# Two graph layers in two f32r parts on eight cores: a projection in two passes, one leading transfer, diagonal blocks placed by transfers, and another order for the last pair

## The chip, the cores and the metric

One Trainium2 chip; the program runs on all 8 cores, one graph on each, without any traffic between them. The metric is the device time of the slowest core in microseconds; lower is better.

## What is computed

For each of 8 graphs (1024 nodes, 256 features), in f32, cut to what matters:

```python
def _layernorm(x, eps=1e-05): ...                    # over the features

def layer0(x, adj, W):                               # W: (256, 512)
    deg = adj.sum(-1, keepdims=True)
    agg = einsum('bij,bjf->bif', adj, x) / maximum(deg, 1e-6)
    return relu(einsum('bnf,of->bno', concatenate([x, agg], 2), W))

def layer1(X, A, kernel, bias):
    Ah = A + eye(1024)
    dh = rsqrt(Ah.sum(-1))
    return relu(einsum('bnm,bmf,fc->bnc', dh[:, :, None] * Ah * dh[:, None, :], X, kernel) + bias)

x = _layernorm(x + layer0(x, adj, W))
x = _layernorm(x + layer1(x, adj, kernel, bias))
```

## The kernel before, in words

The nodes of a graph are 8 tiles of 128. Every operand of a product is kept as two f32r parts, hi (rounded) and lo (what rounding left), and each product is three matmuls: hi hi, hi lo, lo hi. ScalarE rounds (L215), VectorE subtracts (`minus`, L320). All matmuls are one line, L566, so groups are told apart by their tiles. The engines' programs are written out by hand, each a list in program order with semaphores between them; the order in an engine's list is the order of its work.

Stage 1, projection. For each tile t, bank t gets x[t] times W in 512 columns: the first 256 are y = x W2' (the half of W that acts on the aggregate), the last 256 are x W1'. Features come in two halves f of 128, so a tile takes 2 x 3 matmuls of 512 columns, 48 in all, tile by tile. Ahead of them TensorE runs 14 products on a tile of ones (`keep_busy(WARM)`), and 10 more (`FILL`) inside `first_products`, between the first two products and those that need the second half of W. SP issues, in this order (L155 on): w half 0, tile 0 of x transposed, w half 1, tile 1, three pairs of tiles, adjacency tiles 0 to 3, half of x, adjacency tiles 4 to 7, the other half, k, bias.

Stage 2, aggregation. `read_y(t)` on ScalarE reads y_hi and then x W1 (into x1) out of bank t; `lower_y(t)` on VectorE waits for both and forms y_lo. `round_adj(t)` and `lower_adj(t)` form the two parts of the adjacency tile t. `aggregate(t)` takes 24 matmuls of about 256 columns (8 source tiles j, three parts) into bank t, in the place where the projection stood, with the row sums as an extra column. For t = 0 it waits before each j for `y_lo_done`.

GpSimd makes the diagonal blocks of A + I for layer 1: after `aggregate(t)` it writes the rounded block and its rest straight into adj_hi and adj_lo (L204, L207, L209). Between tiles 0 and 1 it also computes k_lo (L202), for which it waits until k has come and ScalarE has rounded it.

Stage 3, first norm, two tiles at a time: `residual0(q)` on VectorE, a root on ScalarE, `inverse_roots0(q)` on VectorE, `norm0(q)` on ScalarE (both tiles normalised, L240, then both scaled and rounded to x1s_hi, L244), `lower_x1s(q)` on VectorE (L392). VectorE starts the next pair's residual before `lower_x1s` of this one.

Stage 4, gather: adj times x1s, transposed, in three pieces of 512, 256 and 256 columns, two feature halves f each. In piece 0 source tiles 0 to 5 are taken tile by tile, f = 0 and 1 together; then, after both tiles 6 and 7 are ready, f = 0 takes 6 and 7, then f = 1. `project1` multiplies the gathered pieces with k, and a second residual and norm end in four outputs, the last of them in two transfers. `project1` of tiles 0 to 3 stands behind source tile 2 of piece 1 and waits for k_lo and both gath_lo of piece 0.

```python
            pe.wait_ge(x1s_lo_done, T)
            pe.wait_ge(diag_done, T)
            for f in range(FT):
                for j in range(T - 2, T):
                    gather(0, f, j)
```

Of the kernel before, what the change touches and what calls it, by code (L numbers as in the profile page):

```python
# [4 lines left out]
F32 = mybir.dt.float32  # L5
# [5 lines left out]
P = 128  # L11
B, N, F = 8, 1024, 256
T = N // P
# [5 lines left out]
XT_GROUPS = ((0, 1), (1, 2), (2, 4), (4, 6), (6, 8))  # L19
WARM = 14  # L20
FILL = 10
# [5 lines left out]
def gnn_two_layers(nc, adjT, x, xT_first, xT_pairs, w, k, bias, out, out_last):  # L27
# [7 lines left out]
    with ctx:  # L35
# [10 lines left out]
        diag = sb("adj_diag", [P, T, P])  # L46
        ident = sb("ident", [P, P])
        xt_raw = sb("xt_raw", [P, T, FT, P], F32, LINE)
        xt_hi = sb("xt_hi", [P, T, FT, P], F32R, LINE)
        xt_lo = sb("xt_lo", [P, T, FT, P], F32R, LINE)  # L50

        w_raw = sb("w_raw", [P, FT, 2 * F])
# [44 lines left out]
        w_loaded = [sem(f"w_loaded{f}") for f in range(FT)]  # L97
        xt_loaded = [sem(f"xt_loaded{g}") for g in range(len(XT_GROUPS))]
# [7 lines left out]
        xt_hi_dve, xt_hi_act, xt_lo_done = sem("xt_hi_dve"), sem("xt_hi_act"), sem("xt_lo_done")  # L106
        y_done, y_lo_done, xw1_out = sem("y_done"), sem("y_lo_done"), sem("xw1_out")
        adj_hi_done, adj_lo_done = sem("adj_hi_done"), sem("adj_lo_done")
# [5 lines left out]
        x1_done, x1s_hi_done, x1s_lo_done = sem("x1_done"), sem("x1s_hi_done"), sem("x1s_lo_done")  # L114
        diag_sum, diag_hi_done, diag_done = sem("diag_sum"), sem("diag_hi_done"), sem("diag_done")
# [34 lines left out]

        @block.sync
        def _(sp):
            def load_xt(g):
                t0, t1 = XT_GROUPS[g]
                source = xT_first[g] if g < 2 else xT_pairs[g - 2]  # L155
                sp.dma_start(xt_raw[:, t0:t1], source).then_inc(xt_loaded[g], 16)
# [7 lines left out]
            def load_w(f):  # L164
                sp.dma_start(w_raw[:, f], w[f]).then_inc(w_loaded[f], 16)

            load_w(0)
            load_xt(0)
            load_w(1)
            for g in range(1, len(XT_GROUPS)):  # L170
                load_xt(g)
# [19 lines left out]
        def _(pool):  # L191
# [7 lines left out]
            for t in range(T):  # L199
                if t == 1:  # L200
                    pool.wait_ge(k_hi_done, 1)
                    nc.gpsimd.tensor_tensor(k_lo[:], k_raw[:], k_hi[:].bitcast(F32), ALU.subtract).then_inc(k_lo_done, 1)  # L202
# [6 lines left out]
                nc.gpsimd.tensor_tensor(a_lo[:, t, cols(t)], diag[:, t], a_hi[:, t, cols(t)].bitcast(F32),  # L209
# [3 lines left out]
        def _(act):  # L213
# [3 lines left out]
            def round_xt(g):  # L217
                t0, t1 = XT_GROUPS[g]
                act.wait_ge(xt_loaded[g], 16)
                copy(xt_hi[:, t0:t1], xt_raw[:, t0:t1]).then_inc(xt_hi_act, 1)  # L220

            def read_y(t):

                act.wait_ge(y_done, t + 1)
                copy(y_hi[:, t, 0:F], banks[:, t, 0:F])
                copy(x1[:, t], banks[:, t, F:2 * F]).then_inc(xw1_out, 1)
# [5 lines left out]
            def root0(q):  # L232
                act.wait_ge(var0_done, q + 1)
                nc.scalar.activation(s[:, 2 * q:2 * q + 2], v[:, 2 * q:2 * q + 2], ACT.Sqrt,
                                     scale=0.25).then_inc(root0_done, 1)

            def norm0(q):
                act.wait_ge(nb_done, q + 1)
                for t in (2 * q, 2 * q + 1):
                    nc.scalar.activation(x1[:, t], x1[:, t], ACT.Identity, scale=inv[:, t, 1:2],  # L240
                                         bias=nb[:, t:t + 1]).then_inc(x1_done, 1)
                for t in (2 * q, 2 * q + 1):
# [30 lines left out]
            for f in range(FT):  # L273
                act.wait_ge(w_loaded[f], 16)
                copy(w_hi[:, f, 0:F], w_raw[:, f, 0:F]).then_inc(w2_hi_done, 1)
            for g in range(1, len(XT_GROUPS)):
                round_xt(g)
                if g >= 3:
                    read_y(g - 3)
            read_y(2)  # L280
            read_y(3)
            for t in range(TH, T - 1):
                round_adj(t - TH)
                read_y(t)
            read_y(T - 1)
            for t in range(TH - 1, T):
# [3 lines left out]
            for q in range(T // 2):  # L290
                root0(q)
                norm0(q)
# [25 lines left out]
        def _(dve):  # L318
# [3 lines left out]
            def lower_xt(g):  # L322
                t0, t1 = XT_GROUPS[g]
                minus(xt_lo[:, t0:t1], xt_raw[:, t0:t1], xt_hi[:, t0:t1]).then_inc(xt_lo_done, 1)

            def round_w1(f):
                dve.wait_ge(w_loaded[f], 16)
                nc.vector.tensor_copy(w_hi[:, f, F:2 * F], w_raw[:, f, F:2 * F]).then_inc(w1_hi_done, 1)

            def lower_w(f):  # L330
                dve.wait_ge(w2_hi_done, f + 1)
                dve.wait_ge(w1_hi_done, f + 1)
                minus(w_lo[:, f], w_raw[:, f], w_hi[:, f]).then_inc(w_lo_done, 1)
# [410 lines left out]
```

## Time and profile before

| | us |
|---|---|
| time, median of 3 runs (lowest, highest) | 78.87 (78.62, 79.23) |
| the profiled execution, its own time | 79.3 |
| its span, slowest core (core 2); all cores | 77.5; 75.4 to 77.5 |
| busy: TensorE, VectorE, ScalarE, GpSimd | 69.1, 55.1, 34.7, 16.1 |
| transfers | 8.33 MB, done by about 27 except the outputs |

The span runs from the first to the last instruction of the core; the time holds 1.8 us more. Rows of a timeline give the start and the length of an instruction, or of several of a kind in a row (x14), and in brackets how long the engine had been idle and what ended it. Matmuls overlap, so their pace is the distance of their starts, not their length.

### The profile page before, as it was taken

The page shows a single profiled execution, that of the slowest core. Times are in us where ns is not written, and L with a number is a line of the kernel's source. Part 1 is how long each engine was busy: PE and PEld are TensorE (multiplying, and loading weights), DVE is VectorE, ACT ScalarE, POOL GpSimd, SP SyncE. Part 2 cuts the span into 40 slices and gives each one's busy share as a digit, 9 for nine tenths or more (in the row PEclk, how much of TensorE's full clock was granted, in tenths as well). Part 3 has the DMA queues.
Part 4 walks back from the last instruction along what each step waited for, and adds up shares of the span by engine and source line. Part 5 has one row for each costly group of instructions (what it writes and reads, how often), then busy time and mean ns, then how long its engine had stood idle before and what let it go on. Part 6 is the DMA issues. An engine that isn't in the chain of part 4 may idle for free.

```text
span 77.5 us, 1294 instructions; the slowest of 8 cores (75.4 to 77.5 us)
## 1 busy us (share of the span) xinstructions
PE 69.1 (89%) x456; PEld 64.0 (83%) x456; DVE 55.1 (71%) x175; ACT 34.7 (45%) x74; POOL 16.1 (21%) x32
## 2 busy tenths in 40 slices
PE   3969999999999999999999999989999999997000
PEld 3959888888999999999999887768999999996000
DVE  1055828399798999999999999123359973886960
ACT  6024648798984631631181451904101182417650
POOL 3000001000048059989962200000000000000000
PEclk9999999999999999999999999999999999999965
DMA  0969999999999100000000000000000012020303
GB/s 19 281 119 295 321 294 311 326 361 353 330 342 314 62 4 0 0 0 8 0 0 0 0 0 0 0 0 0 0 8 0 4 40 95 25 110 0 135 4 135
DMA packets 3462, 8.33 MB, mean 108 GB/s; under 512 B 384, under 2 KB 1024, under 8 KB 3456
## 3 DMA queue, kind: packets, MB, share of 16 engines
q1 hardware_dynamic: 3456, 8.26, 32.9%
q8 instruction: 3, 0.05, 0.3%
q14 instruction: 3, 0.02, 0.1%
HBM read 7.21 MB, written 1.05 MB: 107 GB/s over the span
## 4 chain that ended last, share of the span: by engine, by line
PE 52%; DVE 30%; issue 5%; DMA 5%; ACT 4%; SPq 0%; ACTq 0%
PE banks L566 52%; DVE x L361 5%; DMA xt_raw<-xT_first 5%; DVE x1s_lo L392 4%; DVE stats L365 3%; DVE adj_lo L320 3%; DVE rs_value L370 2%; DVE neg_mean_rstd L386 2%; ACT x L240 1%; DVE rs_sum L382 1%; DVE moments L368 1%; DVE u L404 1%; DVE rs_corr L379 1%; DVE rs_inverse L384 1%; DVE x L356 1%
## 5 line engine op out<-in xcount | busy, mean ns | idle before, releaser
L566 PE MATMUL banks<-y_hi,adj_hi 128*128 128x258 f32 x64 | 18.1, 283 | 0.0
L566 PE MATMUL banks<-y_hi,adj_lo 128*128 128x258 f32 x64 | 18.0, 281 | 0.0
L566 PE MATMUL banks<-y_lo,adj_hi 128*128 128x256 f32 x64 | 18.0, 281 | 0.0
L566 PE MATMUL banks<-adj_hi,x1s_hi 128*128 128x256 f32 (+1 forms) x48 | 15.4, 322 | 0.3 <-DVE x1s_lo L392 0.3
L566 PE MATMUL banks<-adj_hi,x1s_lo 128*128 128x256 f32 (+1 forms) x48 | 15.3, 319 | 0.0
L566 PE MATMUL banks<-adj_lo,x1s_hi 128*128 128x256 f32 (+1 forms) x48 | 15.3, 319 | 0.0
L566 PEld LDWEIGHTS banks<-y_lo,adj_hi 128*128 128x128 f32 x64 | 12.1, 189 | 0.0
L566 PEld LDWEIGHTS banks<-y_hi,adj_hi 128*128 128x128 f32 x64 | 12.1, 189 | 0.0
L566 PEld LDWEIGHTS banks<-y_hi,adj_lo 128*128 128x128 f32 x64 | 12.1, 189 | 0.0
L320 DVE TENSOR_TENSOR adj_lo<-adj_raw,adj_hi 128x1024 fp32r<-128x1024 f32 x8 | 9.7, 1232 | 1.0 <-ACT adj_hi L215 1.0
L566 PEld LDWEIGHTS banks<-adj_hi,x1s_hi 128*128 128x128 f32 x48 | 9.0, 188 | 1.4 <-DVE x1s_lo L392 0.7
L566 PEld LDWEIGHTS banks<-adj_hi,x1s_lo 128*128 128x128 f32 x48 | 9.0, 188 | 0.7
L566 PEld LDWEIGHTS banks<-adj_lo,x1s_hi 128*128 128x128 f32 x48 | 9.0, 188 | 0.7
L215 ACT ACTIVATE adj_hi<-adj_raw 128x1024 fp32r<-128x1024 f32 x8 | 8.3, 1068 | 1.4 <-DMA adj_raw<-adjT 1.3
L204 POOL TENSOR_TENSOR adj_diag<-adj_raw,ident 128x128 f32<-128x128 f32 x8 | 6.2, 769 | 10.0 <-DMA adj_raw<-adjT 10.0
L240 ACT ACTIVATE x<-x,neg_mean_rstd,rs_inverse 128x256 f32<-128x256 f32 x8 | 4.4, 594 | 7.4 <-DVE neg_mean_rstd L386 7.4
L566 PE MATMUL banks<-w_hi,xt_hi 128*128 128x512 f32 x16 | 6.8, 434 | 0.6 <-DVE xt_hi L483 0.6
L566 PE MATMUL banks<-warm 128*128 128x256 f32 x24 | 5.7, 422 | 1.2 <-DVE warm L479 1.2
L566 PE MATMUL banks<-w_hi,xt_lo 128*128 128x512 f32 x16 | 6.6, 420 | 0.0
L566 PEld LDWEIGHTS banks<-warm 128*128 128x128 f32 x24 | 5.4, 329 | 1.3 <-DVE warm L479 1.2
L404 DVE SCALAR_TENSOR_TENSOR u<-banks,rs_inverse,bias_sb 128x256 f32<-128x256 f32 x8 | 3.7, 478 | 3.6 <-PE banks L566 3.6
L207 POOL CAST adj_hi<-adj_diag 128x128 fp32r<-128x128 f32 x8 | 3.4, 423 | 12.8 <-PE banks L566 12.4
(71 smaller groups left out, 117.7 us busy)
## 6 DMA issues: line engine op xcount, KB each, us to landing
adj_raw<-adjT SPq DMA_DIRECT2D x8, 512.0 KB, 11.4
x_sb<-x SPq DMA_DIRECT2D x2, 512.0 KB, 14.1
xt_raw<-xT_pairs SPq DMA_DIRECT2D x3, 256.0 KB, 5.7
out<-x SPq DMA_DIRECT2D x3, 256.0 KB, 2.0
w_raw<-w SPq DMA_DIRECT2D x2, 256.0 KB, 3.6
xt_raw<-xT_first SPq DMA_DIRECT2D x2, 128.0 KB, 4.3
k_raw<-k SPq DMA_DIRECT2D x1, 256.0 KB, 17.0
out_last<-x SPq DMA_DIRECT2D x2, 128.0 KB, 1.7
```

What stands on the lines that cost most here:

```text
L204: nc.gpsimd.tensor_tensor(diag[:, t], raw[:, t, t], ident[:], ALU.add).then_inc(diag_sum, 1)
L207: nc.gpsimd.tensor_copy(a_hi[:, t, cols(t)], diag[:, t]).then_inc(diag_hi_done, 1)
L215: return nc.scalar.activation(o, i, ACT.Copy)
L240: nc.scalar.activation(x1[:, t], x1[:, t], ACT.Identity, scale=inv[:, t, 1:2], bias=nb[:, t:t + 1]).then_inc(x1_done, 1)
L320: return nc.vector.tensor_tensor(o, a, hi.bitcast(F32), ALU.subtract)
L361: nc.vector.scalar_tensor_tensor(x1[:, t], x1[:, t], 0.0, x_sb[:, t], ALU.max, ALU.add).then_inc(resid0_done, 1)
L365: nc.vector.bn_stats(stats[:, t], x1[:, t]).then_inc(stats0_done, 1)
L370: nc.vector.tensor_scalar(v[:, 2 * q:2 * q + 2, 1], moments[:, 2 * q:2 * q + 2, 1], LN_EPS, None, ALU.add).then_inc(var0_done, 1)
L386: nc.vector.scalar_tensor_tensor(nb[:, at], moments[:, at, 0], -1.0, inv[:, at, 1], ALU.mult, ALU.mult).then_inc(nb_done, 1)
L392: nc.vector.scalar_tensor_tensor(x1s_lo[:, t], x1[:, t], inv[:, t, 0:1], x1s_hi[:, t].bitcast(F32), ALU.mult, ALU.subtract).then_inc(x1s_l ...
L404: nc.vector.scalar_tensor_tensor(u1[:, t % 2], proj1_bank(t), inv[:, t, 0:1], bias_sb[:], ALU.mult, ALU.add).then_inc(u1_done, 1)
L566: return nc.tensor.matmul(o, stationary, moving, start=start, stop=stop)
```

## The change

- The projection is done in two passes over the tiles: all of feature half 0 (24 matmuls), then all of half 1 (24), which finishes tile after tile. x transposed is laid out by half, in groups (half, first tile, last tile + 1).
- The first group and w half 0 come in one transfer, `head`. Then: tiles 2 and 3 of half 0, tiles 4 to 7 of half 0, w half 1, tiles 0 to 3 and 4 to 7 of half 1, then as before. `WARM` is 24 and there are no fillers. All of xt_hi is rounded by ScalarE.
- ScalarE reads y_hi and x W1 in separate steps, in a new order; the second waits for `y_lo_done` of its tile, and the aggregation for it. VectorE waits for y_hi only, and makes both parts of adjacency tile 0.
- GpSimd writes the diagonal blocks to tiles of their own as soon as an adjacency tile is loaded, and SP places them by two transfers of 64 KB each into adj_hi and adj_lo, after `aggregate(t)`. k_lo goes from GpSimd to VectorE, behind the last x1s_lo.
- The degrees of two tiles are read in one instruction. In the last pair VectorE normalises, rounds and lowers tile 7, ScalarE does tile 6; piece 0 of the gather takes the tiles in the order 0 to 5, 7, 6, each with both halves f.

```diff
-XT_GROUPS = ((0, 1), (1, 2), (2, 4), (4, 6), (6, 8))
-WARM = 14
-FILL = 10
+XT_GROUPS = ((0, 0, 2), (0, 2, 4), (0, 4, 8), (1, 0, 4), (1, 4, 8))
+WARM = 24
+ROOT_GROUPS = ((0, 2), (2, 4), (4, 6), (6, 8))
+GATHER_ORDER = (0, 1, 2, 3, 4, 5, 7, 6)
...
+            sp.dma_start(head_raw[:], head).then_inc(head_loaded, 16)
+            load_xt(1)
+            load_xt(2)
+            sp.dma_start(w1_raw[:], w1).then_inc(w1_loaded, 16)
+            load_xt(3)
+            load_xt(4)
...
+            for t in range(T):
+                sp.wait_ge(diag_done, t + 1)
+                sp.wait_ge(agg_done, t + 1)
+                sp.dma_start(a_hi[:, t, cols(t)].bitcast(F32),
+                             diag_hi[:, t].bitcast(F32)).then_inc(diag_placed[t], 16)
+                sp.dma_start(a_lo[:, t, cols(t)].bitcast(F32),
+                             diag_lo[:, t].bitcast(F32)).then_inc(diag_placed[t], 16)
...
-                if t == 1:
-                    pool.wait_ge(k_hi_done, 1)
-                    nc.gpsimd.tensor_tensor(k_lo[:], k_raw[:], k_hi[:].bitcast(F32), ALU.subtract).then_inc(k_lo_done, 1)
                 pool.wait_ge(adj_loaded[t], 16)
                 nc.gpsimd.tensor_tensor(diag[:, t], raw[:, t, t], ident[:], ALU.add).then_inc(diag_sum, 1)
                 pool.wait_ge(diag_sum, t + 1)
-                pool.wait_ge(agg_done, t + 1)
-                nc.gpsimd.tensor_copy(a_hi[:, t, cols(t)], diag[:, t]).then_inc(diag_hi_done, 1)
+                nc.gpsimd.tensor_copy(diag_hi[:, t], diag[:, t]).then_inc(diag_hi_done, 1)
...
             nc.scalar.preload_act_table(ACT.Sqrt)
+            round_w2(0)
+            round_xt(0)
+            round_xt(1)
+            round_xt(2)
+            round_w2(1)
+            round_xt(3)
+            round_xt(4)
+            round_y(0)
+            round_y(1)
+            read_xw1(0)
+            round_y(2)
+            round_adj(1)
+            round_y(3)
+            round_y(4)
+            round_y(5)
+            read_xw1(1)
+            round_y(6)
+            round_y(7)
+            round_adj(2)
+            read_xw1(2)
+            read_xw1(3)
+            round_adj(3)
+            read_xw1(4)
+            read_xw1(5)
+            read_xw1(6)
+            read_xw1(7)
+            for t in range(TH, T):
                 round_adj(t)
...
+            def norm_last():
+                t = T - 1
+                dve.wait_ge(nb_done, len(ROOT_GROUPS))
+                nc.vector.tensor_scalar(x1[:, t], x1[:, t], inv[:, t, 1:2], nb[:, t:t + 1],
+                                        ALU.mult, ALU.add).then_inc(x1_last, 1)
+                dve.wait_ge(x1_last, 1)
+                nc.vector.tensor_scalar(x1s_hi[:, t], x1[:, t], inv[:, t, 0:1], None,
+                                        ALU.mult).then_inc(x1s_hi_last, 1)
+                dve.wait_ge(x1s_hi_last, 1)
...
             round_w1(0)
             lower_xt(0)
+            lower_w(0)
+            lower_xt(1)
+            lower_xt(2)
             round_w1(1)
+            lower_w(1)
+            lower_xt(3)
+            lower_xt(4)
+            dve.wait_ge(adj_loaded[0], 16)
+            nc.vector.tensor_copy(a_hi[:, :, cols(0)], raw[:, 0]).then_inc(adj_hi_first, 1)
+            lower_y(0)
+            lower_y(1)
+            lower_adj(0)
+            for t in range(2, 6):
                 lower_y(t)
+            lower_adj(1)
+            lower_y(6)
+            lower_y(7)
+            for t in range(2, 5):
+                lower_adj(t)
             residual0(0)
+            lower_adj(5)
             inverse_roots0(0)
+            lower_adj(6)
+            residual0(1)
+            lower_adj(7)
...
+            residual0(3)
+            lower_x1s(4)
+            lower_x1s(5)
+            inverse_roots0(3)
+            norm_last()
+            lower_x1s(7)
+            lower_x1s(6)
+            dve.wait_ge(k_hi_done, 1)
+            minus(k_lo[:], k_raw[:], k_hi[:]).then_inc(k_lo_done, 1)
...
+                for g in (1, 2):
+                    _, t0, t1 = XT_GROUPS[g]
+                    pe.wait_ge(xt_hi_done, g + 1)
+                    for t in range(t0, t1):
+                        part(t, xt_hi, w_hi, True)
+                        part(t, xt_hi, w_lo)
+                    pe.wait_ge(xt_lo_done, g + 1)
+                    for t in range(t0, t1):
+                        part(t, xt_lo, w_hi)
+            def second_half():
+                pe.wait_ge(w_lo_done, 2)
+                for g in (3, 4):
+                    _, t0, t1 = XT_GROUPS[g]
+                    pe.wait_ge(xt_lo_done, g + 1)
+                    for t in range(t0, t1):
+                        mm(banks[:, t], xt_hi[:, 1, t], w_hi[:, 1])
+                        mm(banks[:, t], xt_hi[:, 1, t], w_lo[:, 1])
+                        mm(banks[:, t], xt_lo[:, 1, t], w_hi[:, 1], stop=True).then_inc(y_done, 1)
             def aggregate(t):
-                pe.wait_ge(adj_hi_done, t + 1)
                 pe.wait_ge(adj_lo_done, t + 1)
+                pe.wait_ge(xw1_out, t + 1)
...
+            for i, j in enumerate(GATHER_ORDER):
+                pe.wait_ge(x1s_lo_done, i + 1)
+                pe.wait_ge(diag_placed[j], 32)
                 for f in range(FT):
                     gather(0, f, j)
```

## Rows read from the trace of the kernel before

**Rows 1.** the page, its head and first part: span, busy us and share

```profile
span 77.5 us, 1294 instructions; the slowest of 8 cores (75.4 to 77.5 us)
...
PE 69.1 (89%) x456; PEld 64.0 (83%) x456; DVE 55.1 (71%) x175; ACT 34.7 (45%) x74; POOL 16.1 (21%) x32
```

**Rows 2.** chain that ended last: start us, us, what

```profile
5.13 19.99 PE banks L566 x106
...
50.94 20.10 PE banks L566 x155
```

**Rows 3.** timeline of core 2 around the gather (start, us), TensorE, then VectorE

```profile
42.11 0.40 PE L566 MATMUL banks<-adj_hi,x1s_hi 128*128 128x512 f32 x1
...
50.27 0.40 PE L566 MATMUL banks<-adj_hi,x1s_lo 128*128 128x512 f32 x1
...
53.83 0.28 PE L566 MATMUL banks<-adj_hi,x1s_hi 128*128 128x256 f32 x1
...
43.62 0.15 DVE L349 TENSOR_SCALAR deg_c<-banks 128x1 f32<-128x1 f32 x1
...
46.67 0.87 DVE L392 SCALAR_TENSOR_TENSOR x1s_lo<-x,rs_inverse,x1s_hi 128x256 fp32r<-128x256 f32 x2
...
50.00 0.88 DVE L392 SCALAR_TENSOR_TENSOR x1s_lo<-x,rs_inverse,x1s_hi 128x256 fp32r<-128x256 f32 x2 [1.56 <-ACT x1s_hi L244]
```

**Rows 4.** timeline of core 2, TensorE, the first stage

```profile
1.19 3.35 PE L566 MATMUL banks<-warm 128*128 128x256 f32 x14 [1.19 <-DVE warm L479]
...
6.12 2.34 PE L566 MATMUL banks<-warm 128*128 128x256 f32 x10
...
9.11 0.72 PE L566 MATMUL banks<-w_hi,xt_hi 128*128 128x512 f32 x2
...
11.06 0.40 PE L566 MATMUL banks<-w_hi,xt_hi 128*128 128x512 f32 x1
...
19.23 0.28 PE L566 MATMUL banks<-y_hi,adj_hi 128*128 128x258 f32 x1
```

**Rows 5.** the same of core 1: fillers and the product behind them

```profile
5.25 2.27 PE L566 MATMUL banks<-warm 128*128 128x256 f32 x10
7.35 0.40 PE L566 MATMUL banks<-w_hi,xt_hi 128*128 128x512 f32 x1
```

**Rows 6.** timeline of core 2, ScalarE, VectorE, GpSimd: when loads land

```profile
8.77 0.63 ACT L215 ACTIVATE xt_hi<-xt_raw 128x512 fp32r<-128x512 f32 x1 [0.27 <-DMA xt_raw<-xT_pairs]
...
4.70 0.29 DVE L483 CAST xt_hi<-xt_raw 128x256 fp32r<-128x256 f32 x1 [0.49 <-DMA xt_raw<-xT_first]
...
5.77 0.29 DVE L328 CAST w_hi<-w_raw 128x256 fp32r<-128x256 f32 x1 [0.32 <-DMA w_raw<-w]
...
11.54 0.46 POOL L204 TENSOR_TENSOR adj_diag<-adj_raw,ident 128x128 f32<-128x128 f32 x1 [10.03 <-DMA adj_raw<-adjT]
```

**Rows 7.** the same, ScalarE and VectorE in the middle of the conversions

```profile
16.01 1.08 ACT L215 ACTIVATE adj_hi<-adj_raw 128x1024 fp32r<-128x1024 f32 x1
16.96 0.40 ACT L215 ACTIVATE y_hi<-banks 128x256 fp32r<-128x256 f32 x1
...
16.77 0.42 DVE L320 TENSOR_TENSOR y_lo<-banks,y_hi 128x256 fp32r<-128x256 f32 x1
```

**Rows 8.** the page, DMA issues: size, median us to landing

```profile
adj_raw<-adjT SPq DMA_DIRECT2D x8, 512.0 KB, 11.4
...
out<-x SPq DMA_DIRECT2D x3, 256.0 KB, 2.0
```

**Rows 9.** timeline of core 2, GpSimd, then VectorE, where they meet

```profile
27.92 1.30 POOL L202 TENSOR_TENSOR k_lo<-k_raw,k_hi 128x512 fp32r<-128x512 f32 x1 [2.94 <-ACT k_hi L215]
29.17 1.51 POOL L204 TENSOR_TENSOR adj_diag<-adj_raw,ident 128x128 f32<-128x128 f32 x1
...
28.00 1.24 DVE L370 TENSOR_SCALAR rs_value<-moments 128x2 f32<-128x2 f32 x1
29.15 1.21 DVE L320 TENSOR_TENSOR adj_lo<-adj_raw,adj_hi 128x1024 fp32r<-128x1024 f32 x1
```

More of the change, by code:

```diff
@@ L289, in _ @@
             copy(k_hi[:], k_raw[:]).then_inc(k_hi_done, 1)
-            for q in range(T // 2):
-                root0(q)
-                norm0(q)
+            for g in range(len(ROOT_GROUPS)):
+                root0(g)
+                norm0(g)
             for f in range(FT):
@@ L574, in project, with first_half, part @@
                 return last
-            def keep_busy(n):
-                for _ in range(n):
-                    mm(banks[:, 7, 0:F], warm[:, 0:P], warm[:], start=True, stop=True)
-            def first_products():
-                def part(t, f, left, right, last=False):
-                    return mm(banks[:, t], left[:, t, f], right[:, f], start=f == 0 and left is xt_hi and right is w_hi,
-                              stop=last)
+            def first_half():
+                def part(t, left, right, start=False):
+                    return mm(banks[:, t], left[:, 0, t], right[:, 0], start=start)
@@ L587, in first_products @@
                 pe.wait_ge(w2_hi_done, 1)
                 pe.wait_ge(w1_hi_done, 1)
-                pe.wait_ge(xt_hi_dve, 1)
-                part(0, 0, xt_hi, w_hi)
+                pe.wait_ge(xt_hi_done, 1)
+                for t in range(2):
+                    part(t, xt_hi, w_hi, True)
                 pe.wait_ge(xt_lo_done, 1)
-                part(0, 0, xt_lo, w_hi)
-                keep_busy(FILL)
-                pe.wait_ge(w2_hi_done, 2)
-                pe.wait_ge(w1_hi_done, 2)
-                part(0, 1, xt_hi, w_hi)
@@ L609, in first_products @@
-                part(1, 1, xt_hi, w_lo, True).then_inc(y_done, 1)
+                for t in range(2):
+                    part(t, xt_lo, w_hi)
+                pe.wait_ge(w_lo_done, 1)
+                for t in range(2):
+                    part(t, xt_hi, w_lo)
[3 more added lines that the diff above has]
+                    for t in range(t0, t1):
+                        part(t, xt_hi, w_hi, True)
+                        part(t, xt_hi, w_lo)
+                    pe.wait_ge(xt_lo_done, g + 1)
+                    for t in range(t0, t1):
+                        part(t, xt_lo, w_hi)
@@ L648, in _ @@
             pe.wait_ge(warm_ready, 1)
-            keep_busy(WARM)
-            first_products()
-            for g, (t0, t1) in enumerate(XT_GROUPS):
-                for t in range(max(t0, 2), t1):
-                    pe.wait_ge(xt_lo_done, g + 1)
-                    for f in range(FT):
-                        mm(banks[:, t], xt_hi[:, t, f], w_hi[:, f], start=f == 0)
-                        mm(banks[:, t], xt_hi[:, t, f], w_lo[:, f])
-                        last = mm(banks[:, t], xt_lo[:, t, f], w_hi[:, f], stop=f == FT - 1)
-                    last.then_inc(y_done, 1)
+            for _ in range(WARM):
+                mm(banks[:, 7, 0:F], warm[:, 0:P], warm[:], start=True, stop=True)
+            first_half()
+            second_half()
             pe.wait_ge(ones_ready, 1)
```

232 lines of the change are left out of this document (100 added, 132 removed).

## The prediction, made before the kernel was run

> **What bounds the kernel now.** I read the head of the page first. The slowest core, core 2, spans 77.5 us, the quickest 75.4. TensorE is busy for 89% of the span, VectorE for 71% [rows 1]. The chain of waits says where that binds: TensorE runs without a break from 5.13 us; the chain leaves it for VectorE from 25.1 us (5.13 + 19.99) on, and comes back at 50.94 [rows 2]. That VectorE stretch looks long but it is not what costs: TensorE worked under it all the time, and only where the chain comes back was it idle. In the gather matmuls begin every 0.233 us (35 steps from 42.11 to 50.27). The stretch of 48 from 42.11 should last 11.20 us and lasts 11.72 (to the 256-column product at 53.83), so the wait for the last two x1s_lo costs 0.52 us [rows 3]. So the bound is TensorE's own sequence. Its length splits in three: up to the first aggregation product at 19.23 us (call this A), from A to the first product of the gather's second piece at 53.83 us (34.60 us), and the tail to 77.5 us (23.67 us).
>
> Stage one has slack. Its 48 real products of 512 columns start every 0.227 us when the clock is high (36 of them from 11.06 to 19.23), so they need 10.90 us, but from the first at 5.13 to A it is 14.10 us [rows 4]. The other 3.2 us are ten filler products (2.14 us) and products at the low clock. Fillers of 256 columns start every 0.214 us, that is 1.2 GHz; 0.227 us for 512 columns is 2.4 GHz. Core 2 changes only around 9.4 us: two products from 9.11 take 0.28 us each, the next ones less [rows 4]. Core 1, which had no idle time ahead of its first product, changes near 7.3 us: ten fillers take 2.10 us, then the products come 0.24 us apart [rows 5]. Core 2 had stood idle 0.59 us before its first product (4.54 to 5.13).
>
> **The change part by part.**
> *Warm-up, fillers, one leading transfer.* 24 warm products from 1.19 us at 0.213 us end at 1.19 + 5.12 = 6.31 us if the clock stays low. The fillers go. The head transfer carries what two transfers brought by 4.70 us [rows 6]; in one, with one issue less, I take 4.5, and 5.2 as the late end. ScalarE rounds w2 and the first two tiles, 0.40 us each as a y_hi [rows 7], by 5.3. VectorE needs 0.29 for w1_hi, 0.42 for xt_lo and, by its double size, 0.8 at most for w_lo, and is done by 6.5. The first product needs 5.3, the fifth, 0.9 us behind it, needs w_lo: neither is late against 6.31. So there is no gap between warm and real work, nor fillers between real products. If the clock changes at R, each us before R does half its work: A = (R + 6.31)/2 + 10.90, on both sides of 6.31. I take R = 7.3, from core 1, because now no core should have a gap, and the slowest of eight counts: A = 17.7 us. With an early R of 5.7, my estimate of the other end (0.6 us after core 2's first product), A is 16.9; with R = 9.4, as core 2 had it, 18.75.
>
> *Are the operands there?* The bytes are the same in another order. Before, 384 KB were there at 4.70, 640 at 5.77, 1280 at 8.77 and 2048 at 11.54 [rows 6]. Between these points, tiles 2-3 (512 KB), 4-7 (768), w1 (1024) and the two second-half quads (1280, 1536) come at about 5.2, 6.4, 7.6, 8.8 and 9.7 us; each costs 0.63 us on ScalarE [rows 6] and some 0.8 on VectorE. The second pass starts at 17.7 - 5.45 = 12.3 us; its last quad is converted by 11.2. This is hidden.
>
> *Two passes give all results late.* y of tile t is ready at A - 0.68(7 - t), so all eight are read in five us instead of nine. ScalarE's order, with 0.40 us at most for a y_hi or an xw1 read, 0.95 for adj_hi [rows 7], has y_hi of tile 7 at A + 0.6. VectorE (0.42 for a y_lo, 1.21 for adj_lo, and for the adj_hi cast that it takes over 0.6, an estimate from 0.29 for a cast of 256 elements against 0.42 for a y_lo) [rows 6, 7, 9] finishes adj_lo 1 at A + 0.7 and y_lo 7 at A + 1.5. TensorE wants y_lo 7 after 21 products of 0.119 us (192 of them from 19.23 to 42.11, [rows 3, 4]), at A + 2.5, and adj_lo 1 at A + 2.9. Cover 1.0 us. The xw1 reads come later, the eighth at A + 3.3, wanted at A + 20. adj_lo 2 to 4 come at A + 2.8, 4.4 and 6.6 against 5.7, 8.6 and 11.4. Cost nil.
>
> *Diagonal blocks.* GpSimd now computes each block beside the loads and no longer waits for the aggregation. SP then issues 16 transfers of 64 KB, behind all loads and ahead of the three paired outputs. It waits first for tile 0's aggregation at A + 3, when nothing but loads is queued, and is through with tile 7 soon after A + 23. No transfer inside the chip is in this trace; the nearest are the outputs of 256 KB that land 2.0 us after issue, and the adjacency loads at 11.4 us, which is queueing behind others [rows 8]. I take 2.5 us; the last pair lands at A + 25.6, wanted at A + 31.3. Even at 8 us it is hidden; 11.4 us in an empty queue would cost 3. Nothing is gained on TensorE either.
>
> *VectorE's tail before the gather.* Before, the last residual starts at 43.62 = A + 24.4 and takes 3.05 us, two x1s_lo and the roots 1.77, then come 1.56 us of waiting for ScalarE's four activations and 0.88 for two x1s_lo, ready at A + 31.65 against a wanted A + 31.3 [rows 3]. Now tile 7 takes three VectorE operations, 0.42 us each at most [rows 7], while ScalarE does two for tile 6 in half of 1.56. Even from the same start tile 7 is ready at A + 24.4 + 3.05 + 1.77 + 1.26 = A + 30.5 and tile 6 at 30.9, wanted at A + 31.3 and A + 32.7. The stall of 0.52 us goes, with 0.8 us to spare. k_lo (0.7 us) moves from GpSimd to VectorE behind these; gath_lo is needed later still. The two degree operations merged per pair save 0.14 us of VectorE time, hidden. Interleaving the two feature halves to the end delays the first gath_hi by 0.7 us; the second was the later one anyhow and does not move, so project still starts 18 products on. Second stage: 34.60 - 0.52 = 34.08 us.
>
> *GpSimd beside VectorE.* A two-element VectorE operation took 1.24 us, from 28.00, while GpSimd's k_lo ran from 27.92 to 29.22; another of that size takes 0.15 [rows 3, 9]. So GpSimd can hold VectorE, and the change moves 24 GpSimd operations from 22 to 43 us to the landings of adjacency tiles, 11.5 to 25 us, beside adj_lo and the new cast. From nothing to 0.46 us each for the operations that meet [rows 6]: for two adj_lo and a cast up to 1.4 us, against the cover of 1.0. I charge nothing: adj_lo at full length (1.21 us) stood beside a 1.51 us GpSimd add, so GpSimd lost there. The Trainium skill, page "SBUF — State Buffer", section "Who interferes with whom", says that VectorE in a two-port mode, or with two SBUF inputs against a reading GpSimd operation, shares an exclusive port pair with GpSimd, and the later starter blocks fully. The row at 28.00 agrees. It speaks against this move, and by it the sum would be at worst 0.4 us longer.
>
> **Sum.** 17.7 + 34.08 + 23.67 = 75.45 us of span, on a core of the profiled execution, 2.0 less than 77.5. That execution took 79.3 us, 1.8 beyond its span: 77.3 us. It lies 0.43 above the median of 78.87, most likely by its own late clock; my R is not taken from core 2, so I take nothing off.
>
> **Rivals.**
> 1. *The clock stays low as long as on core 2* on one of eight cores: A = 18.75, time 78.3, within 1%. For it: that core changed 2 us after core 1. Against: it had idle time that core 1 had not, and the idle is removed. 18%.
> 2. *Conversions crowd.* ScalarE and VectorE do in five us what they did in nine; a delay beyond 1.0 us of y_lo 7 is paid one for one. With 0.46 us from each of the twelve GpSimd operations of the first four tiles, 5.5 us, TensorE stalls 4.5: 81.8 us, slower. It decides from a delay of 3.4 us on (79.7 us). For it: the row at 28.00 and no slack on either engine in that stretch. Against: y_lo reads only one tile outside the banks, GpSimd has three operations to each landing and waits between, and adj_lo did not suffer. 8%; a partial form, a stall of 0.8 to 2.4 us, ends within 1% of before: 6%.
> 3. *Placements come late*, or the head lands after 6.3 us: TensorE idles and the clock falls back or rises late. 77.6 to 79. 4%.
> Forecast 64%. Its own range is 76.6 to 77.9.
>
> **Numbers.** About 1% (0.8 us) is what a measurement of this kernel can tell from no change. Faster by over 1% (below 78.1): the forecast, and 4 of the 10% of rival 3 and of 2's partial form, 68%; within 1%: rival 1 and the other 6%, 24%; slower: 8%. The range 76.4 to 78.6 holds the forecast, a clock early on every core (A = 16.9: 76.5), and rival 1.
>
> **What would show it.** Warm products x24 from 1.19 without idle time before the first real one; 48 products without a gap and A between 16.9 and 18 on all cores; adj_lo 1 and y_lo 7 ahead of their products; 64 KB transfers landing within 3 us; no idle time of TensorE from there to the second piece 34.1 us on; the tail 23.7 us. Wrong would be: idle time in the first aggregation (rival 2), products 0.43 us apart after 8 us (rival 1), or a wait on the placements.

## The result, and the profile after

The changed kernel took 84.31 us (median of 4, 84.10 to 84.56) against 79.05 us before: ratio 1.069, 95% interval [1.063, 1.075]. The forecast was 77.3 us, faster. Read by core, the profiled execution (84.1 us) holds both times:

```profile
core 0: 75.6 us, clock 0.978
core 1: 75.6 us, clock 0.977
core 2: 81.6 us, clock 0.827
core 3: 81.5 us, clock 0.827
core 4: 82.3 us, clock 0.820
core 5: 81.4 us, clock 0.831
core 6: 74.8 us, clock 0.971
core 7: 75.6 us, clock 0.977
```

The four cores at 0.97 to 0.98 of the clock span 74.8 to 75.6 us, which is the forecast of 75.45. The other four span 81.4 to 82.3 us at 0.82 to 0.83, and the slowest core counts. Both cores of a pair (2 and 3, which are of one die, 4 and 5 of the other) lose the clock together: in the four executions 2, 4, 4 and 3 of the four pairs did (13 of 16). None of the four executions of the kernel before, 78.62 to 79.53 us, is long enough for such a fall. Single executions of any kernel on all cores are now and then disturbed in this very way, and the ratios leave out those in which one half of the chip was slower than the other, so counts of fallen pairs (pairs that stay near 0.82 to the end) stand beside them.

The page of core 4 against [rows 1] (its second and third lines are the rows of 40 slices, busy tenths of TensorE and the granted clock in tenths; each slice is 2.06 us):

```profile
span 82.3 us, 1302 instructions; the slowest of 8 cores (74.8 to 82.3 us)
...
PE 74.8 (91%) x456; PEld 70.3 (85%) x456; DVE 54.6 (66%) x170; ACT 33.5 (41%) x72; POOL 15.0 (18%) x31
...
PE   4999999999999999999999999999999999998000
...
PEclk9999988888888888888888888888888888888755
...
PE 91%; DVE 3%; ACT 2%; issue 0%; ACTq 0%
```

TensorE is busier, 91%, and the chain stays on it from the first instruction to the tail ([rows 2] had it leave for VectorE and come back). The clock row tells the rest: tenths 9 for five slices, then 8 (0.81) to the end. The windows of core 4 and, below, of core 0 (stretch, TensorE busy, weights, VectorE, ScalarE, GpSimd, clock, DMA share, GB/s) put the fall between 10.5 and 11 us. Until then TensorE is fully busy on both cores, with as many matmuls; the other columns differ a little, in both directions.

```profile
9.00:10.00 1.00, 1.00 (x6) 0.84 (x5) 0.69 (x1) 0.49 (x2) 0.00 (x0) 1.00 1.03 307
10.00:10.50 0.50, 0.50 (x4) 0.39 (x3) 0.22 (x1) 0.24 (x1) 0.00 (x0) 1.00 0.78 311
10.50:11.00 0.50, 0.50 (x3) 0.41 (x2) 0.47 (x1) 0.00 (x0) 0.00 (x0) 0.86 1.19 401
11.00:20.00 9.00, 9.00 (x42) 7.76 (x41) 6.23 (x12) 5.49 (x13) 7.20 (x14) 0.81 1.01 330
20.00:40.00 20.00, 20.00 (x152) 20.00 (x152) 18.07 (x51) 11.04 (x22) 7.11 (x11) 0.81 0.40 134
```

```profile
9.00:10.00 1.00, 1.00 (x6) 0.84 (x5) 0.69 (x1) 0.34 (x2) 0.00 (x0) 1.00 0.70 270
10.00:10.50 0.50, 0.50 (x4) 0.42 (x3) 0.00 (x0) 0.50 (x1) 0.00 (x0) 1.00 1.03 360
10.50:11.00 0.50, 0.50 (x3) 0.39 (x3) 0.41 (x1) 0.06 (x1) 0.00 (x0) 1.00 0.98 344
11.00:20.00 9.00, 9.00 (x50) 7.82 (x49) 6.84 (x13) 5.96 (x15) 7.17 (x13) 1.00 1.02 333
```

After it, 9 us hold 42 matmuls on core 4 and 50 on core 0. The start of TensorE's list on core 4, on core 2, whose clock rose earlier, and on core 0, whose clock rose later, against [rows 4]:

```profile
1.19 5.34 PE L631 MATMUL banks<-warm 128*128 128x256 f32 x24 [1.19 <-DVE warm L533]
6.37 0.62 PE L631 MATMUL banks<-w_hi,xt_hi 128*128 128x512 f32 x2
...
10.27 0.39 PE L631 MATMUL banks<-w_lo,xt_hi 128*128 128x512 f32 x1
10.50 0.41 PE L631 MATMUL banks<-w_hi,xt_hi 128*128 128x512 f32 x1
10.74 0.43 PE L631 MATMUL banks<-w_lo,xt_hi 128*128 128x512 f32 x1
11.00 1.22 PE L631 MATMUL banks<-w_hi,xt_lo 128*128 128x512 f32 x4
...
18.35 0.30 PE L631 MATMUL banks<-y_hi,adj_hi 128*128 128x258 f32 x1
```

```profile
1.19 4.49 PE L631 MATMUL banks<-warm 128*128 128x256 f32 x24 [1.19 <-DVE warm L533]
5.52 0.63 PE L631 MATMUL banks<-w_hi,xt_hi 128*128 128x512 f32 x2
...
9.85 0.40 PE L631 MATMUL banks<-w_lo,xt_hi 128*128 128x512 f32 x1
10.08 1.22 PE L631 MATMUL banks<-w_hi,xt_lo 128*128 128x512 f32 x4
11.13 0.43 PE L631 MATMUL banks<-w_hi,xt_hi 128*128 128x512 f32 x1
```

```profile
6.48 1.03 PE L631 MATMUL banks<-w_hi,xt_hi 128*128 128x512 f32 x2
7.33 0.64 PE L631 MATMUL banks<-w_hi,xt_lo 128*128 128x512 f32 x2
...
17.81 0.28 PE L631 MATMUL banks<-y_hi,adj_hi 128*128 128x258 f32 x1
```

Core 4: 24 warm products, the first real one at 6.37 with no idle time ahead, already 0.23 us apart (2.4 GHz), the fall 4.3 us later: the product at 10.50 is followed after 0.24 us, that at 10.74 after 0.26. Core 2: real products from 5.52, the fall near 10.1. Core 0: the first two products still 0.43 us apart (6.48 to 7.33), the clock high after them. A is 18.35 on core 4 and 17.81 on core 0, where [rows 4] had 19.23.

Core 4 against core 0: the first stage takes 0.5 us more, the second 56.56 - 18.35 = 38.21 us against 51.89 - 17.81 = 34.08, the tail 82.3 - 56.56 = 25.7 against 23.7. Together 6.7 us. The fall itself cost a little more, since core 4's clock had risen earlier: at a kept clock its 48 products would have ended at 6.37 + 10.90 = 17.27 us (core 6, which kept it, has 6.07 and 16.96), so the fall cost 1.1 us in the first stage and 7.2 in all. These are the rows of the gather ([rows 3]) for core 0, with VectorE's last lines below them:

```profile
40.69 0.40 PE L631 MATMUL banks<-adj_hi,x1s_hi 128*128 128x512 f32 x1
...
51.89 0.28 PE L631 MATMUL banks<-adj_hi,x1s_hi 128*128 128x256 f32 x1
...
43.82 0.88 DVE L446 SCALAR_TENSOR_TENSOR x1s_lo<-x,rs_inverse,x1s_hi 128x256 fp32r<-128x256 f32 x2
...
46.06 0.35 DVE L439 TENSOR_SCALAR x1s_hi<-x,rs_inverse 128x256 fp32r<-128x256 f32 x1
46.45 0.88 DVE L446 SCALAR_TENSOR_TENSOR x1s_lo<-x,rs_inverse,x1s_hi 128x256 fp32r<-128x256 f32 x2
```

The second stage is 34.08 us, to the digit of the forecast; both x1s_lo are ready at 47.33 (46.45 + 0.88), wanted at 49.1. But the kernel before has 34.08 to 34.16 us there on six of its eight cores, and a longer one only on core 2 (34.60) and core 5 (34.81): the stall that the change removes stood on two cores, one of them the slowest. The transfers, against [rows 8], and VectorE and GpSimd at the conversions of core 4, against [rows 7, 9]:

```profile
adj_raw<-adjT SPq DMA_DIRECT2D x8, 512.0 KB, 11.6
...
out<-x SPq DMA_DIRECT2D x3, 256.0 KB, 2.0
adj_hi<-adj_diag_hi SPq DMA_DIRECT2D x8, 64.0 KB, 1.8
adj_lo<-adj_diag_lo SPq DMA_DIRECT2D x8, 64.0 KB, 1.9
```

```profile
14.59 1.33 DVE L360 TENSOR_TENSOR adj_lo<-adj_raw,adj_hi 128x1024 fp32r<-128x1024 f32 x1
...
17.74 1.24 DVE L360 TENSOR_TENSOR adj_lo<-adj_raw,adj_hi 128x1024 fp32r<-128x1024 f32 x1
18.91 0.74 DVE L360 TENSOR_TENSOR y_lo<-banks,y_hi 128x256 fp32r<-128x256 f32 x2
...
23.46 1.49 DVE L360 TENSOR_TENSOR adj_lo<-adj_raw,adj_hi 128x1024 fp32r<-128x1024 f32 x1 [0.81 <-ACT adj_hi L234]
```

```profile
15.21 1.04 POOL L224 TENSOR_TENSOR adj_diag<-adj_raw,ident 128x128 f32<-128x128 f32 x1 [0.36 <-DMA adj_raw<-adjT]
...
17.99 1.32 POOL L228 TENSOR_TENSOR adj_diag_lo<-adj_diag,adj_diag_hi 128x128 fp32r<-128x128 f32 x1
...
23.41 0.46 POOL L228 TENSOR_TENSOR adj_diag_lo<-adj_diag,adj_diag_hi 128x128 fp32r<-128x128 f32 x1
```

The 64 KB placements land in 1.8 to 1.9 us. y_lo 6 and 7 are done at 19.65 = A + 1.3, forecast A + 1.5. GpSimd's operations stretch to 1.04 and 1.32 us (0.46 alone) where they begin while adj_lo runs. The other way round adj_lo pays: the one at 23.46, begun 0.05 us after a GpSimd subtraction of 0.46 us, takes 1.49 instead of 1.21, and core 5 has one of 1.52. So it is the one that begins second that is held up, on either engine. In [rows 9] too adj_lo (29.15) had begun before the add (29.17).

### The profile page after: what moved, and what is told of

Same layout as the page of the kernel before. It is cut to its first block, busy times and chain, and to the rows that moved or that the text cites. A ratio compares the mean times of both kernels' runs of the same rounds, so it can differ in the third digit from the quotient of the medians.

```text
span 82.3 us, 1302 instructions; the slowest of 8 cores (74.8 to 82.3 us)
## 1 busy us (share of the span) xinstructions
PE 74.8 (91%) x456; PEld 70.3 (85%) x456; DVE 54.6 (66%) x170; ACT 33.5 (41%) x72; POOL 15.0 (18%) x31
## 4 chain that ended last, share of the span: by engine, by line
PE 91%; DVE 3%; ACT 2%; issue 0%; ACTq 0%
PE banks L631 91%; DVE u L458 1%; ACT squares L290 1%; ACT squares L287 1%; ACT x L354 1%; DVE rs_corr L522 0%; DVE x L463 0%; ACT rs_root L280 0%; DVE warm L533 0%; DVE rs_recip L484 0%; DVE rstd L526 0%; ACTq L353 0%
## 5 line engine op out<-in xcount | busy, mean ns | idle before, releaser
L631 PE MATMUL banks<-y_hi,adj_lo 128*128 128x258 f32 x64 | 19.6, 306 | 0.0
L631 PEld LDWEIGHTS banks<-y_hi,adj_hi 128*128 128x128 f32 x64 | 14.1, 221 | 0.0
L631 PEld LDWEIGHTS banks<-y_lo,adj_hi 128*128 128x128 f32 x64 | 14.0, 219 | 0.0
L631 PEld LDWEIGHTS banks<-y_hi,adj_lo 128*128 128x128 f32 x64 | 14.0, 219 | 0.0
L631 PEld LDWEIGHTS banks<-adj_hi,x1s_lo 128*128 128x128 f32 x48 | 10.6, 220 | 0.7
L631 PEld LDWEIGHTS banks<-adj_hi,x1s_hi 128*128 128x128 f32 x48 | 10.5, 219 | 0.7
L631 PEld LDWEIGHTS banks<-adj_lo,x1s_hi 128*128 128x128 f32 x48 | 10.5, 219 | 0.7
L360 DVE TENSOR_TENSOR gath_lo<-banks,gath_hi 128x256 fp32r<-128x256 f32 (+1 forms) x6 | 3.0, 508 | 6.4 <-ACT gath_hi L234 6.3
L234 ACT ACTIVATE gath_hi<-banks 128x256 fp32r<-128x256 f32 (+1 forms) x6 | 2.7, 455 | 9.6 <-PE banks L631 9.6
L631 PE MATMUL banks<-w_lo,xt_hi 128*128 128x512 f32 x16 | 6.5, 414 | 0.0
```

The lines of the kernel that those rows point to most:

```text
L234: return nc.scalar.activation(o, i, ACT.Copy)
L360: return nc.vector.tensor_tensor(o, a, hi.bitcast(F32), ALU.subtract)
L631: return nc.tensor.matmul(o, stationary, moving, start=start, stop=stop)
```

## The experiments

Theories. ONSET or EARLY: the clock falls because products on real data run at 2.4 GHz and full pace so soon after the launch. STEP: because they follow products on ones abruptly. ORDER: because the two passes run without pause, whenever they start. LATER PARTS: the placements and the last pair. CHIP: some chips do it, whatever the kernel. The expectations below bring in further names and say there what each means. The kernels under one heading were measured on one chip, with the kernel before beside them; the first result and each heading may have had another chip.

### First chip: warm-up, fillers, the later parts alone

`e1_warm14` and `e2_warm36`, the changed kernel with

```diff
-WARM = 24
+WARM = 14          # e2: 36
```

> The changed kernel with 14 warm products in place of 24. Theory ONSET (the granted clock falls to 0.81 because products on real data start as early as 5.5 us on a clock already high): the first real product then starts near 5.2 us at the low clock and the clock rises later, as before the change; A about 17.5 us, granted clock 0.97 on all cores, 77.3 to 78.3 us. Theory ORDER (two passes without any filler or gap between real products make the fall, whenever they start): clock 0.82 on most cores and 84 to 85 us. Theory LATER PARTS (diagonal transfers, last pair) predicts 84 too.

> The changed kernel with 36 warm products in place of 24, so that real products start after 7.0 us on all cores, with the clock high on all. Theory ONSET: no fall of the granted clock or a rarer one, all cores at 0.97; A about 7.4 + 10.9 = 18.3 us, 78.0 us. Theory ORDER: clock 0.82 on most cores, 85 us. Should it be the length of the run at high clock, warm products counted, the fall comes as often as in the changed kernel and not later than 10.8 us.

Measured, against 79.12 us of before (28 executions, one with one fallen pair): 14 gave 78.34 us, ratio 0.991 [0.987, 0.995], 3 fallen pairs of 32, in 2 of 8 executions, those at 84.7 and 83.5 us; 36 gave 78.79 us, 0.996 [0.993, 1.000], none of 40. With 14, TensorE stood idle up to 1.3 us before the first real product and A spread from 16.2 to 18.7; with 36, A was the first real product plus 10.9 us on every core, 17.8 to 19.0. The same order without pause, some 1.4 us later, keeps its clock, which speaks for ONSET and against ORDER, as far as this chip would have felled the changed kernel.

`e3_before_w24`, the kernel before with

```diff
-WARM = 14
-FILL = 10
+WARM = 24
+FILL = 0
```

> The kernel before with its fillers moved to the front: 24 warm products, no fillers, projection tile by tile as before. Theory ONSET: real products are held back by the loads, whose pauses of TensorE stay; clock 0.97, 78 to 79.5 us, or if the early start alone is enough a fall on some cores and 84 us. Theory ORDER: clock 0.97 on all cores, since the order is that of before. A fall here would clear the two passes.

78.91 us, 0.998 [0.994, 1.002], one fallen pair of 40. Its real products started at 5.8 to 6.5 us, but on six of eight cores TensorE idled again for data, 0.3 to 1.1 us at a time, and A was 18.0 to 18.9. On this chip the warm-up alone brings neither the gain nor the fall; where the changed kernel falls it was not measured.

`e4_rest`, the kernel before with the later parts only:

```diff
-                pool.wait_ge(agg_done, t + 1)
-                nc.gpsimd.tensor_copy(a_hi[:, t, cols(t)], diag[:, t]).then_inc(diag_hi_done, 1)
+                nc.gpsimd.tensor_copy(diag_hi[:, t], diag[:, t]).then_inc(diag_hi_done, 1)
...
+            norm_last()
             lower_x1s(T // 2 - 1)
+            dve.wait_ge(k_hi_done, 1)
+            minus(k_lo[:], k_raw[:], k_hi[:]).then_inc(k_lo_done, 1)
...
+            for i, j in enumerate((0, 1, 2, 3, 4, 5, 7, 6)):
```

> The kernel before with only the later parts of the change: diagonal blocks made early on GpSimd and placed by 16 transfers, k_lo on VectorE, tile 7 by VectorE and gathered ahead of tile 6; projection and warm-up as before. Theories ONSET and ORDER: clock 0.97 on all cores, TensorE without the idle time before the last pair, 0.3 to 0.5 us quicker than before: 78.4 us. Theory LATER PARTS: clock 0.82 and 84 us.

79.03 us, 0.997 [0.991, 1.002], one fallen pair of 40: the time is the same within its interval. In the trace, from A to the gather's second piece, it is 34.08 us on all eight cores (18.06 to 52.14 on core 0, 19.45 to 53.53 on core 4), where core 2 had 34.60 and core 5 34.81 before and the other six had 34.08 to 34.16 already. LATER PARTS is unlikely as a cause, and out by `e8_ones_first` below, which has them all and does not fall.

### Second chip: the changed kernel beside variants

`e5_again` is the changed kernel, `e6_warm30` has 30 warm products.

> The changed kernel itself once more, beside the others on one chip. If the fall of the granted clock belongs to the kernel, most cores show 0.82 and the time is 84 us, while the kernel before shows it at most in single executions. If it belonged to the chip on which the first result was taken, the clock is 0.97 here and the time 77.3 to 78 us.

> The changed kernel with 30 warm products. Theory ONSET (real products from 5.5 us on at high clock bring the fall): real products start between 6.2 and 7.6 us, the fall is rare, 78.0 us, between 24 and 36 warm products. Theory CHIP: as the changed kernel, shifted by 0.6 us later. If the fall still comes in most executions, 84.5 us, and the border lies between 30 and 36.

Before: 78.80 us (7 executions, one with two fallen pairs). The changed kernel: 84.21 us, 1.072 [1.062, 1.081], 19 of 24 pairs fallen, in every one of 6 executions. 30 warm products: 85.16 us, 10 of 24 pairs, also in every execution, and so no faster: one pair is enough. The border is not a sharp one.

`e7_fill`, the changed kernel with the fillers back:

```diff
-WARM = 24
+WARM = 14
+FILL = 10
...
+                for _ in range(FILL):
+                    mm(banks[:, 7, 0:F], warm[:, 0:P], warm[:], start=True, stop=True)
                 for g in (1, 2):
```

> The changed kernel with 14 warm products ahead and 10 fillers of ones behind the first six real products, which is the warm-up of the kernel before in the new order. Theory ONSET: the bulk of the real products starts at 7.5 to 8.5 us, no fall, clock 0.97; A = 17.9 to 18.5, 78.2 us. Theory ORDER (two passes without pause): the fall comes all the same, 84 to 85 us.

79.45 us, 1.010 [1.003, 1.018], 0 of 16 pairs. No fall, as ONSET said (with 14 warm products and fillers at once, so which of the two keeps the fall away is not separated), but a full us slower than expected: idle time of 1.4 us on core 1 and 0.8 on core 6 let the clock rise late (A 20.1 and 19.8; the best core 17.1).

`e8_ones_first`, the first pass on ones (this kernel leaves half of the features out of the first products):

```diff
                 def part(t, left, right, start=False):
-                    return mm(banks[:, t], left[:, 0, t], right[:, 0], start=start)
+                    mm(banks[:, t, 0:F], warm[:, 0:P], warm[:], start=True, stop=True)
+                    return mm(banks[:, t, F:2 * F], warm[:, 0:P], warm[:], start=True, stop=True)
...
-                        mm(banks[:, t], xt_hi[:, 1, t], w_hi[:, 1])
+                        mm(banks[:, t], xt_hi[:, 1, t], w_hi[:, 1], start=True)
```

> The changed kernel with the 24 products of the first pass (each of 512 columns) replaced by two products of 256 columns each on the tile of ones, so that the first pass leaves no sum and y is short of half its features; everything after it keeps its timing. Theory REAL DATA (it is the current of products on real data, so early, that lowers the clock, not the engine being busy): no fall at 10 us, clock 0.97, 77 to 77.5 us. Theory BUSY (TensorE dense at high clock from 5.5 us, whatever the data): clock 0.82 as in the changed kernel, 84 us.

77.59 us, 0.986 [0.980, 0.993], 0 of 16 pairs. TensorE had no pause here either (A 16.9 to 17.7 us), and its first pass took about as long. The data of that pass differ, and one thing more: each product of 512 columns has become two of 256, with twice as many weight loads (loading busy for all of the 4 us from 6 to 10 on core 0, against 3.3 of them in `e5_again`). Real products run without pause from 11.4 to 12.2 us on and leave the clock alone. BUSY falls, and REAL DATA stands, though a first pass of half-width products on real data was not run. Out is also any theory in which the later real products, the placements or the last pair bring the fall. The clock rows of the two, `e5_again` first, then `e8_ones_first`:

```profile
PEclk9999988888888888888888888888888888888755
```

```profile
PEclk9999999999999999999999999999999999999855
```

It is also the price of the change without the fall, measured on a chip that falls: 1.2 us faster, where the forecast had 1.6 below the median.

### Third chip: time, density, fewer warm products

`e9_late_start` and `e10_interleaved`:

```diff
             pe.wait_ge(warm_ready, 1)
+            pe.wait_ge(head_loaded, 16)
```

```diff
-                    return mm(banks[:, t], left[:, 0, t], right[:, 0], start=start)
+                    last = mm(banks[:, t], left[:, 0, t], right[:, 0], start=start)
+                    if t < 4 or (t < 6 and left is xt_hi):
+                        mm(banks[:, 7, 0:F], warm[:, 0:P], warm[:], start=True, stop=True)
+                    return last
```

> The changed kernel with TensorE's whole program held back until the head transfer has landed (some 3 us later): the same 24 warm products, the same first pass behind them. Theory STEP (the fall comes from going from ones to real products at the high clock, or from a short time at that clock before them, at whatever time of the kernel): falls on most cores as in the changed kernel, now about 4.5 us after the first real product at 9 us, so near 13.5 us, and 87 us. Theory EARLY (it is the time since the launch at which real products run at high clock): no falls, 80.5 us.

> The changed kernel with a product on ones (256 columns, 0.11 us at high clock) behind 16 of the first 20 real products of the first pass; real products still start at 5.5 to 6.5 us. Theory DENSITY (real data at full pace in the first 4.5 us): falls rare, clock 0.97, 1.7 us longer than without, 79.2 us. Theory START (the first real products at high clock set it off, however dense): falls on most cores near 10 to 10.9 us, 86 us.

`e11_warm20` and `e12_warm36_again` differ in `WARM` alone.

> The changed kernel with 20 warm products: 1.19 + 4.26 = 5.45 us at the low clock, just where the data comes, so that the clock rises on most cores among real products and no high clock on ones stands ahead of them. Theory STEP: falls rarer than with 24 warm products (32 of 40 pairs of cores), towards the 3 of 32 with 14; 77.8 us without one. Theory EARLY: falls as often as with 24, 84 us.

> 36 warm products once more, on the chip of this call. If the number of warm products and not the chip decides, no fall in any execution, 78.8 us and 0.3 to 0.7% below the kernel before. If it was the other chip, falls as with 24 and 30.

Before: 79.11 us (19 executions, none fallen).

| | us | ratio | fallen pairs |
|---|---|---|---|
| late start | 80.69 | 1.024 [1.016, 1.031] | 0 of 16 |
| interleaved | 79.16 | 1.005 [1.001, 1.010] | 0 of 40 |
| 20 warm | 76.94 | 0.975 [0.968, 0.982] | 2 of 24, in 2 of 6 executions (83.7, 83.4 us) |
| 36 warm | 78.73 | 0.999 [0.995, 1.002] | 0 of 40 |

20 warm products were the surprise: real products start at 4.9 to 5.6 us, A is 16.2 to 17.1. But the changed kernel was not among these four, so the counts could be the chip's.

### Fourth and fifth chip: variant or chip?

`f1_warm24` (the changed kernel), `f2_warm20`, `f3_late` and `f4_inter` repeat the above together; `g1_warm24` and `g2_warm20` do so once more.

> The changed kernel a third time, beside its variants on one chip. Theory KERNEL (the fall of the granted clock belongs to it on every chip): 0.82 on most pairs of cores, 84 us in nearly every execution. Theory CHIP: this chip, like that of the last call perhaps, shows none, 77.5 us.

> 20 warm products again. With falls in one pair of cores in twelve or so, most executions 76.9 us, 2.5% below the kernel before, and one in three to six near 83.5 us. If the last chip was a kind one and 20 is as bad as 24, 84 us in nearly every execution.

> TensorE's program held back until the head transfer has landed, again. Theory EARLY (real products at full pace so soon after the launch): no falls, 80.7 us, also where the changed kernel falls. Theory STEP: falls as in the changed kernel, 87 us.

> Products on ones between the first real products, again. Theory DENSITY: no falls or rare ones, 79.2 us, also where the changed kernel falls. Theory START: falls on most cores, 86 us.

Fourth chip, before 80.24 us: the changed kernel 79.04 us, 1.5% below, 20 warm products 78.40 us, 0.977 [0.972, 0.981], late start 1.023 [1.016, 1.029], interleaved 1.000 [0.995, 1.006]. No pair falls for good in any kernel. Instead all kernels, before too, show 0.93 to 0.98 on average: the clock row of the changed kernel has 0.81 only for a while and comes back.

```profile
PEclk9999999988888888999999999999999999999995
```

So CHIP is right in part: `f1_warm24` did not fall for good here, and its variants can't show what prevents that. Their traces, one execution each, do say when the clock goes to 0.81 for a while: at 13.3 to 15.5 us in `f1_warm24` (real products from 5.4 to 6.5), at 18.5 to 19.8 in `f4_inter`, and in `f3_late`, whose first real products come at 8.7 to 10.1, at 17.5 to 20 on six cores but near 12.3 on cores 6 and 7, where these are the windows of core 6:

```profile
12.00:13.00 1.00, 1.00 (x6) 0.83 (x5) 0.23 (x1) 0.00 (x0) 0.86 (x3) 0.87 1.03 332
13.00:24.00 11.00, 11.00 (x54) 9.57 (x53) 6.66 (x11) 6.54 (x15) 7.59 (x16) 0.81 1.00 334
```

In these single traces a late start does not keep the clock, which speaks against EARLY as the whole rule, and with products on ones in between the dip comes later.

> The changed kernel, on one more chip, beside 20 warm products. It fell to 0.82 for the rest of the kernel in 10 of 10 executions on two chips (84.2 us) and in none of 5 on a third (79.0 us, 1.5% below the kernel before there). Either of these two outcomes: near 84 us, or 77.3 to 79 us.

> 20 warm products. If the chip makes the changed kernel fall, theory WARM-UP says that 20 falls rarely (one pair of cores in twelve), most executions at 77 us; theory CHIP says that 20 falls as 24 does, 83.5 us in nearly every execution. If the changed kernel does not fall here, both are faster than before, 20 by 0.8% more than 24, and the question stays open.

Fifth chip, before 79.22 us (11 executions, none fallen): the changed kernel 77.36 us, 0.978 [0.969, 0.987], with one fallen pair in one of 4 executions (83.86 us); 20 warm products 76.97 us, 0.975 [0.970, 0.979], none in 6. Here the forecast of 77.3 is met.

## Why the prediction was wrong

**The step that failed** is the sum itself: "17.7 + 34.08 + 23.67". All three terms took TensorE's pace from rows at the full granted clock and carried it to the end. The rivals had the clock only as late to rise (1) or falling back after idle time (3); that it could be taken away by dense work was in none, nor in the range. The missing term is what the fall to 0.81 costs: 7.2 us on core 4 (1.1, 4.1 and 2.0 us in the three stages), of which 6.7 show against core 0. Core 4 spans 82.3 us against the 75.45 of the sum.

What is shown about it, on the second chip: it hangs on the first pass (with products on ones in its place 0 of 16 pairs, `e8_ones_first`, against 19 of 24, `e5_again`), and 14 warm products with ten fillers inside that pass remove it (`e7_fill`, 0 of 16). The kernel before, whose real products at the high clock begin at 7 to 9 us, fell in one of 7 executions there. And how often it comes is not the kernel's alone: in 4 of 4 executions of the first result and 6 of 6 on the second chip (whether these are two chips is not known), in 1 of 4 on the fifth and 0 of 5 on the fourth. Each chip was measured once, so the chip and the moment can't be told apart. What is only argued: that it is the data of the first pass and not the width of its products, and that the time since the launch decides, rather than what stands ahead of the first real products. 36 warm products never fell in 20 executions and the late start never in 8, but on chips where the changed kernel was absent or did not fall, and on the fourth the late start lost the clock for 5 to 15 us, on two cores earlier than the changed kernel did. Open is whether 20 warm products fall on a chip where 24 always do, why chips differ, and why pairs fall together.

The Trainium skill, page "TensorE: Matmul & The Clock Gate", section "Seeing it yourself", describes a limit on peak current that takes a whole die to 13/16 of its clock once three of its cores run dense products, and that products on ones don't trip. The trace agrees in the level (0.81) and, as far as `e8_ones_first` goes, in the data. It does not agree that the whole die goes or that all such kernels do: pairs fell, and the kernel before kept eight cores busy from 10 us on (TensorE 89% of the span) with 1 fallen pair in 28 executions on the first chip. I had read past it because the trace of before showed 1.00 throughout; a rule that speaks of dense work on all cores was a rival to this change and needed a chance of its own.

**Point by point, where the clock held:**
- A = (R + 6.31)/2 + 10.90: 16.96 to 17.81 us on the four cores that kept the clock, forecast 17.7 for the slowest. ScalarE begins on the head transfer at 3.71 to 4.47, forecast 4.5.
- Operands, y_lo, adj_lo: no idle time of TensorE anywhere in the first two stages. Rival 2 did not come. The price that it gave to a meeting with GpSimd was right at most (adj_lo up to 0.31 us longer, up to 0.46 in the prediction) and the cover held it; but the reading behind "I charge nothing", that GpSimd loses, was wrong: in its row adj_lo had begun first.
- Placements: 1.8 to 1.9 us, forecast 2.5; hidden.
- The last pair: 34.08 us, as forecast, also alone (`e4_rest`). The 0.52 us taken off stood in the second stage of core 2; six cores of eight had nothing to lose there. The tail: 23.7 us, as forecast.
- Rival 1 did not come. `e1_warm14` and `e7_fill` brought idle time back, and A went to 18.7 and 20.1 on some cores; that the idle time alone does it is not shown, as core 6 of `e1_warm14` idled longest, 1.30 us, and had A at 16.95.

So the mechanism of the gain held where the clock did, and on the fifth chip so did its size; the time was wrong by 7 us on the chip of the result, because the clock itself was taken as given.

## What to carry to other kernels

Packing TensorE without pause at the start of an eight-core kernel can cost more than the pause did: look at the granted clock of every core in several executions, not of the slowest in one, before and after. A product on ones is not only a way to raise the clock: a first pass of them did not bring the fall, so how many stand ahead of the first real product is a knob to measure. 24 took 84 us in the first result and on the second chip, and 77.4 on the fifth, where 20 took 77.0; 36 cost 1.8 us against 20 and never fell in 20 executions. A version to prefer by these runs is the one with 20 (0.975, 0.977 and 0.975 on three chips without its two fallen executions, 2 of 80 pairs fallen), with the reservation that no chip that always fells 24 has run it.

## What the runs showed of the hardware

- The fall to 0.81 slows the matmuls by less than the clock alone would (1/0.81, 23% more time): in the aggregation of core 4 they start 0.133 us apart (192 in 43.95 - 18.35 = 25.60 us) against 0.119, 12% more; the products of 512 columns on core 2 0.262 (four from 10.08 to 11.13) against 0.227, 16% more.
- On the twelve fallen cores of three traces (the first result, `e5_again`, `e6_warm30`) it came 4.3 to 5.3 us after the first real product and lasted to the end of the kernel. On the fourth chip of the experiments it came at 12 to 20 us, by kernel and core, and ended 4 to 15 us later, the two cores of a pair within 0.5 us of each other; on cores 4 and 5 of `f3_late` it came a second time, near 68.3 us, with TensorE busy throughout.
- A transfer of 64 KB inside the chip lands 1.8 to 1.9 us after issue (medians of core 4), SP spends 0.5 to 0.6 us on issuing one.
- When a GpSimd operation and an adj_lo of VectorE meet, the second to begin is held up: GpSimd operations of 0.46 us take 1.0 to 1.5 us, an adj_lo of 1.21 up to 1.5.
